# Score products of a conv-attention kernel on 32-row quarters of the array, in batches of up to four

## The chip, the cores and the metric

The kernel runs as one program on the 8 cores of one Trainium2 chip. The time is the device time of the slowest core in microseconds; the median of three runs of the kernel before is 405.58 us (404.66 to 406.05). Engines are named as the profile names them: PE (TensorE, matmuls), PEld (its weight loads), DVE (VectorE), ACT (ScalarE), POOL (GpSimd), SP (SyncE, which only issues DMAs here).

## What is computed

Cut to what matters here:

```
c1 = conv3x3(elu(x), W1) + b1;  c2 = conv3x3(c1, W2) + b2;  a, b = split(c2)
c3 = a * sigmoid(b)                        # f: 4096 tokens of 128 channels, 4 images
q, k, v = f@Wq + bq, f@Wk + bk, f@Wv + bv  # 4, 4 and 16 channels
dot = q k^T / 4 - 1e10 * (token n may not see m >= n)
p = exp(dot - max(dot));  attention = (p v) / sum(p)
x = x + c3 + (attention, 8 times) @ W3 + b3
# then linear attention over the tokens, and a mixture of 64 experts (top 8 tokens each)
```

Two cores share an image. Both compute its whole convolution and attention, and each the half of the channels that it has to give out.

## The kernel before

The 4096 tokens are cut into 8 groups of 512 (`GT`), each of 4 tiles of 128 (`NT`). A list of steps (`PLAN`, from `plan()`) is written out once, and every engine walks through it in that order and does its own part of each step. `conv_steps()` gives 288 steps of convolution products (96 for the first conv, 192 for the second; each three or six matmuls at L695) with the work of the other engines that belongs to them. `attention_steps()` gives the attention: for group g, `max` steps (one score tile of up to 512 keys for 128 queries, product at L769, its maximum taken by DVE at L1345), then `negmax`, `fold`, `foldhigh`, `foldq`, which bring the negative maximum of each query into the stationary rows beside q (`qm`), and then `exp` steps (one score tile of 128 keys for up to 512 queries, product at L791, exponential by ACT at L1126). 144 `max` and 136 `exp` steps are there in all; those on the diagonal get a mask added by a further product of an identity and a mask tile (L772, L794). While the `exp` steps of group g run, the `max` steps of group g+1 stand between them. `plan()` spreads the convolution steps between the attention steps by the costs in `SLACK`, so that the gated output `c3` of each group (step `gate`, POOL, L1667) is there when its `qkv` step is due. The last `gate` ends the convolution.

q and k are split in a high part (fp32r) and the rest. Each of the four 32-row quarters of `qst` and `kst` holds one of the four pairs of parts, in 4 rows of it, so that one product over all 128 rows sums them. ACT makes a full and a high copy of q and of k from the banks (L1097, L1102, L1107, L1108), and DVE subtracts by a column of constants (L1322, L1325). The folded maximum goes bank, DVE sum (L1366), ACT high part (L1116), DVE split (L1376). v is turned by four transposes of `kv` (L843).

Five PSUM banks (`RING_BANKS`; seven after the last `gate`) go round as a ring: each score tile, and each product of the steps `qkv`, `v`, `fold`, `mix`, `ct` and `gram`, takes the bank that has been free in the order of the list for longest, and PE waits there for the reader of what was in it (`ring_bank`). Conv products use banks 0 and 1, the value products bank 5. The value products (L818) of four `exp` steps are issued together after the `exp` step two further on (`BATCH`, `LAG`); each uses one of four column quarters of the array. `copy` (ACT, L1136) and `mix` (PE L832, DVE L1395 to L1402) finish a group.

## Time and profile before

| | us |
|---|---|
| median of three runs | 405.58 |
| the profiled execution, own time | 406.82 |
| its span, slowest core (core 3 of 401.1 to 404.8) | 404.8 |
| PE busy | 356.8 (88%) |
| PEld busy | 260.2 (64%) |
| DVE busy | 269.7 (67%) |
| ACT busy | 177.9 (44%) |
| POOL busy | 131.5 (32%) |
| granted clock of core 3, mean (1 is full speed) | 0.966 |

Busy time is the time in which an instruction of the engine was running; products overlap, so that the length of one matmul (0.40 us) is more than the time from its start to that of the next. An idle time in square brackets stands ahead of the instruction that ended it, with what released it. The stages of the span are, by the steps above: to about 76 us the start and convolution alone; to 241 us convolution with attention; from 241 us, the last `gate`, to 293 us attention alone, `exp` of group 6 with `max` of group 7; to 318.5 us the `exp` steps of group 7; then the linear attention, the choice of tokens and the experts.

### The profile page before, as it was taken

The page shows a single profiled execution, that of the slowest core. Times are in us where ns is not written, and L with a number is a line of the kernel's source. Part 1 is how long each engine was busy: PE and PEld are TensorE (multiplying, and loading weights), DVE is VectorE, ACT ScalarE, POOL GpSimd, SP SyncE. Part 2 cuts the span into 40 slices and gives each one's busy share as a digit, 9 for nine tenths or more (in the row PEclk, how much of TensorE's full clock was granted, in tenths as well). Part 3 has the DMA queues.
Part 4 walks back from the last instruction along what each step waited for, and adds up shares of the span by engine and source line. Part 5 has one row for each costly group of instructions (what it writes and reads, how often), then busy time and mean ns, then how long its engine had stood idle before and what let it go on. Part 6 is the DMA issues. An engine that isn't in the chain of part 4 may idle for free. (4 is left out here: it accounts for less than half of the span.)

```text
span 404.8 us, 6470 instructions; the slowest of 8 cores (401.1 to 404.8 us)
## 1 busy us (share of the span) xinstructions
PE 356.8 (88%) x2398; PEld 260.2 (64%) x2398; DVE 269.7 (67%) x608; ACT 177.9 (44%) x305; POOL 131.5 (32%) x147
## 2 busy tenths in 40 slices
PE   4656798899999999899999979989988868999986
PEld 2456788788988887786775755644634655385225
DVE  4999956584956957857958868979731367482023
ACT  2433416355425344444446536556577216931001
POOL 0464486777863343240230220200210026500000
PEclk9768799999999999999999999999999996999999
DMA  7710111100000000001000009709700091539952
GB/s 167 187 47 2 33 34 32 50 2 2 0 2 2 27 2 26 2 0 28 1 2 26 2 0 309 238 0 300 245 2 0 17 285 48 208 109 319 316 193 104
DMA packets 8031, 34.09 MB, mean 84 GB/s; under 512 B 1344, under 2 KB 1984, under 8 KB 4800
## 3 DMA queue, kind: packets, MB, share of 16 engines
q1 hardware_dynamic: 8000, 33.68, 26.7%
q8 instruction: 19, 0.31, 0.3%
q14 instruction: 12, 0.10, 0.1%
HBM read 32.62 MB, written 1.05 MB: 83 GB/s over the span
## 5 line engine op out<-in xcount | busy, mean ns | idle before, releaser
L1126 ACT ACTIVATE ex<-ps 128x512 f32<-128x512 f32 (+1 forms) x136 | 75.0, 586 | 63.4 <-PE ps L791 47.5
L695 PE MATMUL ps<-cp,w2s 128*128 128x256 f32 (+2 forms) x624 | 94.3, 288 | 4.5 <-issue 2.5
L1345 DVE TENSOR_REDUCE mpart<-ps 128x1 f32<-128x512 f32 (+2 forms) x144 | 86.1, 637 | 17.3 <-PE ps L769 16.8
L695 PEld LDWEIGHTS ps<-cp,w2s 128*128 128x128 f32 x624 | 85.3, 193 | 11.4 <-issue 6.0
L791 PE MATMUL ps<-qm,kst 128*128 128x512 f32 (+2 forms) x144 | 53.4, 400 | 3.7 <-DVE qm L1376 2.9
L769 PE MATMUL ps<-kst,qst 128*128 128x512 f32 (+2 forms) x144 | 56.3, 407 | 0.4 <-ACT ex L1126 0.3
L695 PE MATMUL ps<-xp,w1s 128*128 128x256 f32 (+1 forms) x252 | 40.7, 316 | 8.7 <-DVE xp L1281 7.1
L695 PEld LDWEIGHTS ps<-xp,w1s 128*128 128x128 f32 x252 | 36.7, 213 | 13.9 <-issue 7.9
L818 PE MATMUL ps<-ex,vs 128*17 128x512 f32 (+2 forms) x288 | 38.4, 562 | 3.5 <-ACT ex L1126 3.5
L791 PEld LDWEIGHTS ps<-qm,kst 128*128 128x128 f32 x144 | 26.4, 188 | 17.4 <-ACT ex L1126 8.5
L769 PEld LDWEIGHTS ps<-kst,qst 128*128 128x128 f32 x144 | 26.7, 189 | 16.1 <-ACT ex L1126 6.4
L1655 POOL TENSOR_TENSOR p<-p 128x256 f32<-128x256 f32 x24 | 21.3, 889 | 36.9 <-ACT p L1078 36.9
L1680 POOL TENSOR_SCALAR rs<-mv 128x4 f32<-128x4 f32 x8 | 1.8, 228 | 96.3 <-issue 86.4
L1078 ACT ACTIVATE p<-ps 128x512 f32<-128x512 f32 x24 | 14.3, 595 | 33.4 <-PE ps L695 29.2
L1667 POOL TENSOR_TENSOR c<-p 128x512 f32<-128x512 f32 x8 | 12.2, 1526 | 26.8 <-DVE p L1303 26.8
L1656 POOL TENSOR_TENSOR p<-p 128x256 f32<-128x256 f32 x24 | 19.4, 806 | 0.0
L1303 DVE SCALAR_TENSOR_TENSOR p<-ps,cols,p 128x512 f32<-128x512 f32 x16 | 11.9, 747 | 9.6 <-POOL p L1656 7.4
L408 POOL TENSOR_TENSOR z2t<-T 128x512 f32<-128x512 f32 x7 | 8.1, 1156 | 27.8 <-DVE T L1298 19.9
L1156 ACT ACTIVATE z<-T,rs 128x128 f32<-128x128 f32 x28 | 11.6, 485 | 7.2 <-DVE rs L1505 7.2
L818 PEld LDWEIGHTS ps<-ex,vs 128*17 128x17 f32 x288 | 5.0, 95 | 12.9 <-ACT ex L1126 7.6
L1281 DVE TENSOR_TENSOR xp<-zt,xp 128x1280 fp32r<-128x1280 f32 (+1 forms) x7 | 11.0, 1574 | 3.1 <-ACT xp L1069 3.1
L1384 DVE TENSOR_TENSOR xn<-ps,xn 128x512 f32<-128x512 f32 x8 | 5.5, 684 | 11.0 <-PE ps L843 11.0
(201 smaller groups left out, 602.3 us busy)
## 6 DMA issues: line engine op xcount, KB each, us to landing
wa<-in_f SPq DMA_DIRECT2D x15, 1024.0 KB, 12.0
late<-in_f SPq DMA_DIRECT2D x3, 1024.0 KB, 9.1
xn<-in_x_nat SPq DMA_DIRECT2D x8, 256.0 KB, 3.2
zt<-in_f SPq DMA_DIRECT2D x2, 1024.0 KB, 7.7
T<-in_f SPq DMA_DIRECT2D x2, 1024.0 KB, 8.3
xi<-in_x_cm SPq DMA_DIRECT2D x6, 320.0 KB, 3.0
T<-in_w SPq DMA_DIRECT2D x1, 1152.0 KB, 10.6
left<-in_f SPq DMA_DIRECT2D x1, 1024.0 KB, 8.7
```

Of the source, the lines that this page charges most:

```text
L695: mm = pe.matmul(acc[:, a, dst, :], w[:, wi, dy, form, lo:lo + C], x[:, xi_, src, form, :], start=(m == wi == xi_ == 0), stop=(m >= HALF - ...
L769: mm = pe.matmul(bank[:, 0:w], qst[:, g % 2, 128 * r:128 * r + 128], kst[:, GT * c:GT * c + w], start=True, stop=(c < g))
L791: mm = pe.matmul(bank[:, at:at + w], kst[:, 128 * i:128 * i + 128], qm[:, g % 2, q0:GT], start=True, stop=not diag)
L818: mm = pe.matmul(pvbank[QUAD * q:QUAD * q + VW, q0:GT], vs[:, i, :], e[:, at:at + w], start=(i < 4 and not (g == 0 and i > 0)), stop=(i >= ...
L1078: act.activation(mc, conv_bank((k, g, "sum")), ACT.Copy).then_inc(m_copied.sem, 1)
L1126: act.activation(ex[:, n % ESL, 0:w], ring(("exp", g, u))[:, 0:w], ACT.Exp).then_inc(e_out.sem, 1)
L1156: ins = act.activation(z2[:, 128 * tile:128 * tile + 128], T[:, tile, :], ACT.Identity, bias=rs[:, n % LS, 2, r:r + 1], scale=rs[:, n % LS ...
L1303: ins = dve.scalar_tensor_tensor(out=(sg if k == "c2b" else ya).rearrange("p (n a) -> p a n", a=2), in0=own, scalar=cols[:, col:col + 1], ...
L1345: dve.tensor_reduce(mpart[:, g % 2, r, c:c + 1], ring(st)[:, 0:w], AX.X, ALU.max).then_inc(smax.sem, 1)
L1655: pool_e.tensor_tensor(ms[:, 0:GT // 2], mc[:, 0:GT // 2], mc[:, GT // 2:], ALU.add)
L1656: pool_e.tensor_tensor(ms[:, GT // 2:], mc[:, 0:GT // 2], mc[:, GT // 2:], ALU.subtract).then_inc(m_added.sem, 1)
L1667: pool_e.tensor_tensor(c3[:, GT * g:GT * g + GT], ya, sg, ALU.mult).then_inc(c3_out.sem, 1)
```

## The change

Every quarter of `qst`, `kst` and `qm` now holds all four pairs of parts (16 rows), two rows for the maximum (high and low) and, in `kst`, high and low parts of four of the v channels: 26 rows (`ROWS`). A score product contracts over the rows of one quarter alone; score tile n of the list uses quarter n mod 4. The list is written in other order: two `exp` steps, then the `max` steps that belong to them, then the other steps, and no convolution step stands between them. `batches()` cuts what follows each other into batches of up to four tiles; the mask products of a batch and the value products come after it. One semaphore counts the products for maxima and one those for exponentials. q, k and the folded maximum are read by DVE from the bank and split there; the bank is held until DVE is done. `foldhigh` is gone. v is turned by products of `kst` and a selection of 16 columns (`vsel`). `mix` stands one slot earlier, right behind `copy` or a few convolution steps after it. `stack` (the DVE split of q and k) stands, from group 1 on, ahead of the next score step behind its `qkv`. The scale of q is applied to its weights once, at the start, with two more columns in `hb`.

```diff
 EPS = 1e-5
 BIG = 3e38
 SPLIT = 2
-VROW = DK + 1
+FROW = DK * SPLIT * SPLIT
+VROW = FROW + SPLIT
+VQ = DV // 4
+ROWS = VROW + SPLIT * VQ
...
 
+def masked(st):
+
+
+    return st[0] == "exp" and st[2] >= NT * st[1] or st[0] == "max" and st[3] == st[1]
+
+
+def batches(steps):
+
+
+    out, here = [], []
+    for st, after in zip(steps, steps[1:] + [("end",)]):
+        if st[0] in ("max", "exp"):
+            here.append(st)
+        kinds = [s[0] for s in here if masked(s)]
+        if here and (after[0] not in ("max", "exp") or len(here) == BATCH or after[0] in kinds and not masked(after)):
+            out.append(here)
+            here = []
+    return out
+
+
 def attention_steps():
 
 
     out = [("qkv", 0), ("stack", 0), ("v", 0), ("qkv", 1), ("stack", 1), ("v", 1)]
     out += [("max", 0, r, 0) for r in range(NT)]
-    out += [("negmax", 0), ("fold", 0), ("foldhigh", 0)]
+    out += [("negmax", 0), ("fold", 0)]
     out += [("foldq", 0)]
...
-            out += [("exp", g, u)] + steps
-            if g and u == COPY_AT:
+        for u in range(0, len(beside[g]), 2):
+            us = range(u, min(u + 2, len(beside[g])))
+            steps = [st for v in us for st in beside[g][v]]
+
+            stacks, values = ([st for st in waiting if st[0] == name] for name in ("stack", "v"))
+            late = [st for st in steps if st[0] in ("stack", "v") and ("qkv", st[1]) in steps]
+            late += [st for st in steps if st[0] == "v" and ("stack", st[1]) in waiting]
+            out += stacks + [st for st in steps if st[0] == "stack" and st not in late]
+            steps = values + [st for st in steps if st[0] != "stack" and st not in late]
+            waiting = late
+            out += [("exp", g, v) for v in us]
+            out += [st for st in steps if st[0] == "max"]
+            if g and COPY_AT in us:
                 out += [("copy", g - 1)]
+            out += [st for st in steps if st[0] != "max"]
     g = GROUPS - 1
     out += [("copy", g)]
     out += [("mix", g), ("stats", g), ("z", g), ("gram", g)]
...
         level = max(level, n) + max(rate, 0.0) * step
+        if after[0] in ("max", "exp"):
+            continue
         while n < len(conv) and n + 1 <= level:
             out.extend(conv[n])
             n += 1
...
 
-        readers = {"q": q_high, "k": k_high, "v": v_out, "fold": fold_sum, "mh0": t_half, "mh1": t_out,
+        readers = {"q": q_st, "k": k_st, "v": v_out, "fold": qm_out, "mh0": t_half, "mh1": t_out,
                    "ct": ct_out, "gram": gram_out, "zt": zt_out}
...
             def v_turn(g):
 
-                pe.wait_ge(k_val.sem, k_val.at(g))
-                turn(("v", g), kv)
+
+                pe.wait_ge(k_st.sem, k_st.at(g))
+                bank = ring_bank(("v", g))
+                for t in range(NT):
+                    at = GT * g + 128 * t
+                    mm = pe.matmul(bank[:, DV * t:DV * t + DV], kst[:, at:at + 128], vsel[:, :], start=True, stop=True)
+                mm.then_inc(mmm.sem, 1)
+
+            def rows_of(key):
+
+                first = QUAD * group_of_rows[key]
+                return slice(first, first + ROWS)
 
             def max_scores(g, r, c):
 
 
                 if r == 0 and c == 0:
                     pe.wait_ge(k_st.sem, k_st.at(g))
-                bank = ring_bank(("max", g, r, c))
+                bank, rows = ring_bank(("max", g, r, c)), rows_of(("max", g, r, c))
                 w = GT if c < g else 128 * (r + 1)
-                mm = pe.matmul(bank[:, 0:w], qst[:, g % 2, 128 * r:128 * r + 128], kst[:, GT * c:GT * c + w],
-                               start=True, stop=(c < g))
-                if c == g:
-                    mm = pe.matmul(bank[:, w - 128:w], identr[:, :], maskr[:, 0, :], start=False, stop=True)
-                mm.then_inc(smm.sem, 1)
...
                     pe.wait_ge(qm_out.sem, qm_out.at(g))
-                bank = ring_bank(("exp", g, u))
+                bank, rows = ring_bank(("exp", g, u)), rows_of(("exp", g, u))
                 at = 0
                 for i, _ in score_units(g)[u]:
-                    diag = i >= NT * g
-                    q0 = 128 * (i - NT * g) if diag else 0
+                    q0 = max(0, 128 * (i - NT * g))
                     w = GT - q0
-                    mm = pe.matmul(bank[:, at:at + w], kst[:, 128 * i:128 * i + 128], qm[:, g % 2, q0:GT],
-                                   start=True, stop=not diag)
-                    if diag:
-                        mm = pe.matmul(bank[:, at:at + 128], identr[:, :], maskr[:, 1, :], start=False, stop=True)
+
+                    mm = pe.matmul(bank[:, at:at + w], kst[rows, 128 * i:128 * i + 128], qm[rows, g % 2, q0:GT],
+                                   start=(at == 0), stop=(i < NT * g), skip_group_check=True)
                     at += w
-                mm.then_inc(smm.sem, 1)
+                if i < NT * g:
+                    mm.then_inc(sexp_ps.sem, 1)
...
+            closes = {tuple(b[-1]): b for b in batches(PLAN)}
             for st in PLAN:
                 if st[0] in stages:
                     stages[st[0]](*st[1:])
-
                 if st[0] == "exp":
                     late_values.append(st[1:])
-                full = late_values[:BATCH]
-                if st[0] == "exp" and len(late_values) >= BATCH + LAG and full[0][0] == full[-1][0]:
-                    values(full[0][0], [u for _, u in full])
-                    del late_values[:BATCH]
+                if st in closes:
+                    for key in closes[st]:
+                        if masked(key):
+                            (mask_exp if key[0] == "exp" else mask_max)(*key[1:3])
+                    full = late_values[:BATCH]
+                    if len(late_values) >= BATCH + LAG and full[0][0] == full[-1][0]:
+                        values(full[0][0], [u for _, u in full])
+                        del late_values[:BATCH]
                 if st[0] == "copy":
...
 
                 act.wait_ge(mmm.sem, mmm.at(midx[("q", g)]))
-
-                if g >= 2:
-                    act.wait_ge(qm_out.sem, qm_out.at(g - 2))
-                act.activation(qv[:, g % 2, :], ring(("q", g)), ACT.Identity, scale=0.25,
-                               bias=hb[:, 1:2]).then_inc(q_val.sem, 1)
-
                 if g:
                     act.wait_ge(q_st.sem, q_st.at(g - 1))
-                act.activation(qh[:, :], ring(("q", g)), ACT.Identity, scale=0.25,
-                               bias=hb[:, 1:2]).then_inc(q_high.sem, 1)
+                act.activation(qh[:, :], ring(("q", g)), ACT.Identity, scale=con[:, K_NQ:K_NQ + 1],
+                               bias=hb[:, 0:1]).then_inc(q_high.sem, 1)
                 act.wait_ge(mmm.sem, mmm.at(midx[("k", g)]))
                 if g:
                     act.wait_ge(k_st.sem, k_st.at(g - 1))
-                act.activation(kv[:, :], ring(("k", g)), ACT.Identity, bias=cols[:, 4:5]).then_inc(k_val.sem, 1)
-                act.activation(kh[:, :], ring(("k", g)), ACT.Identity, bias=cols[:, 4:5]).then_inc(k_high.sem, 1)
-
-            def foldhigh(g):
-
-                act.wait_ge(fold_sum.sem, fold_sum.at(g))
-
-                if g:
-                    act.wait_ge(qm_out.sem, qm_out.at(g - 1))
-                act.activation(fh[:, :], qv[:, g % 2, :], ACT.Copy).then_inc(fold_high.sem, 1)
+                act.activation(kh[:, :], ring(("k", g)), ACT.Identity, scale=con[:, K_NK:K_NK + 1],
+                               bias=hb[:, 2:3]).then_inc(k_high.sem, 1)
...
+                dve.tensor_tensor(hb[:, 2:3], cols[:, 4:5], con[:, K_NK:K_NK + 1], ALU.mult)
+                dve.tensor_scalar(hb[:, 0:1], cols[:, 3:4], con[:, K_NQ:K_NQ + 1], 0.25, ALU.mult, ALU.mult)
                 dve.tensor_scalar(hb[:, 1:2], cols[:, 3:4], 0.25, None, ALU.mult).then_inc(s_set, 1)
                 dve.wait_ge(s_set, 1)
 
...
 
                 dve.wait_ge(q_high.sem, q_high.at(g))
-                k = sidx[("max", (g - 2) % GROUPS, NT - 1, (g - 2) % GROUPS)]
 
                 if g >= 2:
-                    dve.wait_ge(smm.sem, smm.at(k))
-                dve.scalar_tensor_tensor(out=qst[:, g % 2, :], in0=qh[:, :].bitcast(F32), scalar=con[:, K_NQ:K_NQ + 1],
-                                         in1=qv[:, g % 2, :], op0=ALU.mult, op1=ALU.add).then_inc(q_st.sem, 1)
+                    dve.wait_ge(smax_ps.sem, smax_ps.at(xidx[("max", g - 2, NT - 1, g - 2)]))
+                dve.scalar_tensor_tensor(out=qst[:, g % 2, :], in0=ring(("q", g)), scalar=hb[:, 1:2],
+                                         in1=qh[:, :].bitcast(F32), op0=ALU.add, op1=ALU.subtract).then_inc(q_st.sem, 1)
                 dve.wait_ge(k_high.sem, k_high.at(g))
-                dve.scalar_tensor_tensor(out=kst[:, GT * g:GT * g + GT], in0=kh[:, :].bitcast(F32),
-                                         scalar=con[:, K_NK:K_NK + 1], in1=kv[:, :], op0=ALU.mult,
-                                         op1=ALU.add).then_inc(k_st.sem, 1)
+                dve.scalar_tensor_tensor(out=kst[:, GT * g:GT * g + GT], in0=ring(("k", g)), scalar=cols[:, 4:5],
+                                         in1=kh[:, :].bitcast(F32), op0=ALU.add, op1=ALU.subtract).then_inc(k_st.sem, 1)
 
             def v(g):
...
                     dve.wait_ge(dg_out.sem, dg_out.at(g - 1))
-                dve.tensor_reduce(nm[:, :], mpart[:, g % 2, :, 0:g + 1], AX.X, ALU.max,
+                dve.tensor_reduce(nm[:, :], mpart[:, g % 2, :, 0:g + 1], AX.X, ALU.max, negate=True)
+                dve.tensor_reduce(nmh[:, :], mpart[:, g % 2, :, 0:g + 1], AX.X, ALU.max,
                                   negate=True).then_inc(nm_out.sem, 1)
                 dve.wait_ge(nm_out.sem, nm_out.at(g))
                 k = midx[("fold", (g - 1) % GROUPS)]
                 if g:
                     dve.wait_ge(mmm.sem, mmm.at(k))
-                dve.tensor_copy(dg[:, :, DK:QUAD + DK + 1:QUAD],
-                                nm[:, :].unsqueeze(2).broadcast_to([128, NT, 2])).then_inc(dg_out.sem, 1)
-
-            def fold(g):
+
+                split = dg[:, :, :].rearrange("p t (q n) -> p t q n", n=QUAD)
+                high = nmh[:, :].bitcast(F32).unsqueeze(2).broadcast_to([128, NT, 4])
+                dve.tensor_copy(split[:, :, :, FROW], high)
+                dve.tensor_tensor(split[:, :, :, FROW + 1], nm[:, :].unsqueeze(2).broadcast_to([128, NT, 4]), high,
+                                  ALU.subtract).then_inc(dg_out.sem, 1)
+
+            def foldq(g):
 
                 dve.wait_ge(mmm.sem, mmm.at(midx[("fold", g)]))
-                dve.tensor_tensor(qv[:, g % 2, :], ring(("fold", g)), qv[:, g % 2, :], ALU.add).then_inc(fold_sum.sem, 1)
-
-            def foldq(g):
-
-                dve.wait_ge(fold_high.sem, fold_high.at(g))
-
-                h = (g - 2) % GROUPS
-                k = sidx[("exp", h, len(score_units(h)) - 1)]
                 if g >= 2:
-                    dve.wait_ge(smm.sem, smm.at(k))
-                dve.scalar_tensor_tensor(out=qm[:, g % 2, :], in0=fh[:, :].bitcast(F32), scalar=con[:, K_NQ:K_NQ + 1],
-                                         in1=qv[:, g % 2, :], op0=ALU.mult, op1=ALU.add).then_inc(qm_out.sem, 1)
+                    dve.wait_ge(sexp_ps.sem, sexp_ps.at(eidx[("exp", g - 2, len(score_units(g - 2)) - 1)]))
+                dve.tensor_tensor(qm[:, g % 2, :], ring(("fold", g)), qst[:, g % 2, :].bitcast(F32),
+                                  ALU.add).then_inc(qm_out.sem, 1)
```

Left out: the buffers that go (`qv`, `kv`, `fh`) and come (`vsel`, `nmh`), the place of the first conv's weight sums, the names of the semaphores, `mask_max` and `mask_exp` (which issue the mask products as before), one ACT copy that fills `vsel`, and the layout of `wqkv` and the biases on the host.

## Rows read from the trace of the kernel before

**Rows 1.** Windows: stage, length, busy us (instructions) of PE, PEld, DVE, ACT, POOL, PEclk, DMA share, GB/s
```profile
76.50:116.90 40.40, 38.70 (x291) 35.57 (x292) 27.86 (x46) 17.37 (x26) 29.58 (x28) 1.00 0.01 1
116.90:241.20 124.30, 120.17 (x825) 93.15 (x823) 92.38 (x216) 58.59 (x101) 37.18 (x42) 1.00 0.03 9
241.20:293.00 51.80, 47.70 (x272) 27.85 (x270) 44.98 (x107) 30.11 (x56) 6.35 (x7) 1.00 0.67 214
293.00:318.50 25.50, 21.57 (x132) 9.75 (x132) 5.17 (x23) 18.16 (x35) 1.26 (x2) 1.00 0.00 1
```

**Rows 2.** Groups of instructions by line and shape: whole run, busy us, mean ns, idle before
```profile
L1345 DVE TENSOR_REDUCE mpart<-ps 128x1 f32<-128x512 f32 x120 | 77.0, 682 | 17.2 <-PE ps L769 16.8
...
L769 PE MATMUL ps<-kst,qst 128*128 128x512 f32 x120 | 48.9, 424 | 0.3 <-ACT ex L1126 0.3
L791 PE MATMUL ps<-qm,kst 128*128 128x512 f32 x120 | 47.0, 417 | 3.7 <-DVE qm L1376 2.9 <-DVE mpart L1345 0.4 <-DVE T L1402 0.2
...
L772 PE MATMUL ps<-maskr,identr 128*128 128x128 f32 x32 | 7.5, 235 | 0.0
```

**Rows 3.** Timeline of PE, conv and score products alternating: start us, length us
```profile
185.28 0.53 PE L695 MATMUL ps<-cp,w2s 128*128 128x256 f32 x3
185.64 0.40 PE L769 MATMUL ps<-kst,qst 128*128 128x512 f32 x1
185.88 0.40 PE L791 MATMUL ps<-qm,kst 128*128 128x512 f32 x1
186.11 0.52 PE L695 MATMUL ps<-cp,w2s 128*128 128x256 f32 x3
```

**Rows 4.** Timeline of PE, full fp32 products and a quartet of value products in four column quarters
```profile
179.51 1.02 PE L753 MATMUL ps<-c,wqs 128*128 128x512 f32 x2
180.37 1.02 PE L755 MATMUL ps<-c,wqs 128*128 128x512 f32 x2
...
181.46 0.52 PE L695 MATMUL ps<-cp,w2s 128*128 128x256 f32 x3
181.91 1.03 PE L818 MATMUL ps<-ex,vs 128*17 128x512 f32 x8
182.88 0.63 PE L695 MATMUL ps<-cp,w2s 128*128 128x256 f32 x3
```

**Rows 5.** Timeline of the weight loads (PEld): a quartet's eight, and two of 128 columns
```profile
293.73 0.13 PEld L818 LDWEIGHTS ps<-ex,vs 128*17 128x17 f32 x8 [0.37 <-ACT ex L1126]
...
314.26 0.19 PEld L791 LDWEIGHTS ps<-qm,kst 128*128 128x128 f32 x1
...
314.37 0.19 PEld L794 LDWEIGHTS ps<-maskr,identr 128*128 128x128 f32 x1
```

**Rows 6.** Timeline of DVE, eight maxima without a gap
```profile
272.23 4.86 DVE L1345 TENSOR_REDUCE mpart<-ps 128x1 f32<-128x512 f32 x8
```

**Rows 7.** Waits of the score products for a bank: us in total, times, longest
```profile
PEld ps L769 <- ACT ex L1126: 6.4, 8, 0.9
PEld ps L769 <- DVE mpart L1345: 6.4, 10, 0.9
```

**Rows 8.** Timeline of the last group: one round of four exponentials and a quartet
```profile
301.85 2.07 ACT L1126 ACTIVATE ex<-ps 128x512 f32<-128x512 f32 x4 [0.59 <-PE ps L791]
302.99 1.05 PE L818 MATMUL ps<-ex,vs 128*17 128x512 f32 x8 [0.48 <-ACT ex L1126]
```

**Rows 9.** Timeline of DVE and ACT, the last fold of the maximum
```profile
289.44 0.19 DVE L1354 TENSOR_REDUCE nm<-mpart 128x4 f32<-128x32 f32 x1
...
290.83 0.69 DVE L1366 TENSOR_TENSOR qv<-ps,qv 128x512 f32<-128x512 f32 x1 [0.58 <-PE ps L843]
...
291.61 0.62 ACT L1116 ACTIVATE fh<-qv 128x512 fp32r<-128x512 f32 x1
...
292.27 0.75 DVE L1376 SCALAR_TENSOR_TENSOR qm<-fh,con,qv 128x512 fp32r<-128x512 f32 x1 [0.75 <-ACT fh L1116]
```

**Rows 10.** Timeline of PE, the first q product
```profile
59.45 1.12 PE L753 MATMUL ps<-c,wqs 128*128 128x512 f32 x2 [0.69 <-DVE hb L1258]
```

More of the change, by code:

```diff
@@ L164, in attention_steps @@
             beside[h][u].append(st)
[L165 removed]
+        for n, name in enumerate(("negmax", "fold", "foldq")):
             u = min(int(len(beside[g - 1]) * MAX_END) + FOLD_STEP * n, len(beside[g - 1]) - 1)
             beside[g - 1][u].append((name, g))
+    waiting = []
     for g in range(GROUPS):
[L169 to L171 removed]
+        for u in range(0, len(beside[g]), 2):
[10 more added lines that the diff above has]
+            if g and COPY_AT in us:
                 out += [("copy", g - 1)]
+            out += [st for st in steps if st[0] != "max"]
     g = GROUPS - 1
@@ L242, in plan @@
     at, n, level = 0.0, 0, 0.0
-    for st in att:
+    for st, after in zip(att, att[1:] + [("end",)]):
         must = max([k for a, k in due if a <= at], default=0)
@@ L1462, in _ @@
                       "low_x": low_x, "low_c": low_c, "pixels": pixels, "stack": stack, "max": maxima,
-                      "negmax": negmax, "fold": fold, "foldq": foldq,
+                      "negmax": negmax, "foldq": foldq,
                       "mix": mix, "ct": ct, "v": v, "stats": stats, "z": z, "gram": gram}
@@ L1738 @@
     con[DV::QUAD, K_DEN] = 1.0
-    con[:, K_NQ] = np.where(i // QUAD % SPLIT == 1, -1.0, 0.0)
-    con[:, K_NK] = np.where(i // QUAD // SPLIT == 1, -1.0, 0.0)
+    row, quad = i % QUAD, i // QUAD
+    con[:, K_NQ] = np.where(row < FROW, row // DK % SPLIT, 0)
+    con[:, K_NK] = np.where(row < FROW, row // DK // SPLIT, (row >= VROW + VQ) & (row < ROWS))
+    for k in range(SPLIT * VQ):
+        con[VROW + k::QUAD, K_SEL:K_SEL + DV] = np.eye(DV)[k % VQ::VQ]
     con[:, K_POW:K_POW + NT] = -0.5
```

71 lines of the change are left out of this document (44 added, 27 removed).

## The prediction

> **What bounds the kernel now.** I read the windows first [rows 1]. From 76.5 to 241.2 us PE is busy for 158.9 of 164.7 us and DVE for 120.2: PE is the bound, and what it saves there can shorten the stage. From the last gate at 241.2 us to 293 us PE is busy for 47.7 and DVE for 45.0 of 51.8 us: two engines stand near their limit, and relief on PE runs into DVE after at most 6.8 us. From 293 to 318.5 us ACT's exponentials and the value products take turns; behind that come the linear attention and the experts, whose steps the change leaves as they are. The clock was 1.00, the higher of its two levels (2.4 GHz), in all four stages.
>
> Then the prices. In the groups of instructions [rows 2] a full score product lasts some 0.42 us, but that overlaps the next; the price of one is the step from start to start in the timeline, 0.23 us, and three conv products take 0.36 us [rows 3]. 280 score tiles cost PE some 60 us. A maximum costs DVE 0.61 us (eight in 4.86) [rows 6], an exponential ACT 0.52 us (four in 2.07) [rows 8].
>
> **The change, part by part.**
>
> *Quarters.* What four products in four row quarters cost is in no row. The nearest thing is the quartet of value products in four column quarters [rows 4]. A full fp32 product goes as two instructions and takes 0.86 us from start to start; four in four quarters, eight instructions, take 0.97 us and not 3.44. So they do run side by side, and 0.11 us is left over for going back to full products. In front, the quartet starts 0.09 us later than the 0.36 us of the three conv products ahead of it would have it. I take 0.20 us for going in and out of quarters. Four tiles side by side then cost 0.23 + 0.20 = 0.43 us where they cost 0.92.
>
> *Weights.* A quartet's eight loads of 17 columns lie in 0.13 us altogether, so loads for different quarters overlap; but loads of 128 columns follow each other at 0.11 us [rows 5], and those are the ones the score tiles need. If they overlap in quarters too, nothing is added; if not, 0.11 us for each tile after the first. I take the middle, 0.055 us, since one row speaks for either end. A batch of four then saves 0.32 us (ends 0.49 and 0.16), one of three 0.15, one of two nothing; a lone tile loses 0.20 if full products stand on both sides and nothing if it follows a batch, and I take nothing.
>
> *How many.* The order written out by the code has 90 batches: 54 of four, 5 of three, 18 of two, 13 of one. Six of four and one of three belong to the last group, where PE waits anyway. By stage: until the fourth gate (116.9 us) 3 of four, 1.0 us; to the last gate 25 of four and 3 of three, 8.5 us; from there to 293 us 20 of four and 1 of three, 6.6 us. The 64 mask products stay full ones [rows 2] and only stand behind their batch.
>
> *Banks.* A batch wants four of the five ring banks at once. If one bank is spare, its fourth tile takes the bank of the third tile of the batch before, which is free only when DVE has taken its first maximum: some 0.5 us for the product and 0.61 us for the maximum [rows 6], more where other DVE work stands in between. Three conv steps (1.1 us) or value products (0.97 us) mostly stand between batches. Today such waits of L769 sum to 12.8 us of the weight loader's time over the whole run [rows 7]. PE issues in order, so what is queued behind such a wait, conv and value products and with them ACT and POOL, waits too. I bound it from nothing to 0.5 us a batch and take 0.1 us, since conv and values cover it: 2.5 us to the last gate.
>
> *Stack.* `stack` now stands right behind `qkv`, in which two products take 1.7 us [rows 4] and ACT's copy of k some 0.7 more; DVE waits there in front of the maxima. That is at most 2 us of DVE for each of six groups; PE covers it while convolution is left, and I charge 1.0 us ahead of the last gate and 0.5 us behind it.
>
> *After the last gate.* PE's 6.6 us meet DVE at 45.0 us [rows 1]. DVE loses 0.69 us a group (L1366), and gains a second `negmax` (0.19 us, L1354) and one small subtraction [rows 9]. No convolution is left to smooth it. I take 3.5 us, less the 0.5 above: 3.0.
>
> *The fold.* DVE sum, ACT part, DVE split run from 290.83 to 293.02 us [rows 9]. One DVE sum from the bank of 0.69 us takes their place, 0.4 us later for the added small operations: ends at 291.9. The first products of group 7 wait for it, so 1.1 us lie on the path there. In earlier groups other products cover it, and nothing is counted.
>
> *ACT* loses three copies of 0.6 to 0.7 us a group, some 16 us in all. It is not the bound to 293 us (58.6 of 124.3 and 30.1 of 51.8 busy [rows 1]): nothing. `mix` earlier loses cover of a score product or two, 0.2 us in the last groups: nothing seen. v turned by four products instead of four transposes: same loads, nothing.
>
> *Start.* PE waits 0.69 us for the last of the setup on DVE [rows 10]; three more small operations stand ahead of it: 0.4 us lost. If that wait were gone, they would cost nothing.
>
> *Last group.* One round is 0.59 + 2.07 = 2.66 us [rows 8]: two exponentials (1.04), value products behind them (0.97), then the first product of the next four until its exponential starts (0.5). Of the four score products only the first is in this loop, so quarters save nothing here. Everything later moves with it; the early expert weights are long in by then. SP's loads (x at `foldq`) keep their order.
>
> **Sum**: 1.0 + (8.5 - 2.5 - 1.0) + 3.0 + 1.1 - 0.4 = 9.7 us. The profiled execution took 406.8 us (span 404.8 and 2.0 around it), so 397.1 of its like; it stands 1.2 us above the median of the runs, so 395.9, say 396 us.
>
> **The pages.** The trace has no row quarters to price. For them the Trainium skill, "TensorE: Matmul & The Clock Gate", section "Measured speedup vs the span model", gives 3.07 times for four row tiles of 512 columns. By that page, as an estimate, a batch of four would cost 0.92 / 3.07 = 0.30 us and the 25 batches to the last gate would save 15.5 us where I count 8.5. That figure of the Trainium skill lies between my forecast and the first rival, and no run here shows it yet.
>
> **The rivals.**
>
> *Quarters nearly free.* Loads overlap and nothing is paid for going in and out: a batch of four costs 0.23 us, saves 0.69, one of three 0.46, one of two 0.23. To the last gate, with its 10 batches of two, that is 17.3 + 1.4 + 2.3 = 21.0, less 3.5 for banks and stack; before 116.9 us 2.3; behind the last gate DVE caps it at 6; with 0.7 of fold and start 26.5 us: 379 us. For it: the eight loads in 0.13 us. Against: the 0.09 and 0.11 us around each quartet. Chance 0.20.
>
> *Banks, the slower side.* The fourth tile's wait is the place: DVE's list has operations of 0.7 to 1.4 us between maxima, and a batch asks for its banks all at once where the kernel before asked for one at a time with 0.36 us of conv between. Without any such wait the change gains 9.7 + 2.5 = 12.2 us. At 0.35 us for each of the 48 batches of four ahead of the last group the waits cost 16.8: 4.6 us more than before, 410 us. It decides from 0.25 us a batch. For it: both rows of waits [rows 7] name DVE and ACT already, and DVE is 87% busy behind the last gate. Against: 0.9 us was the longest such wait. Chance 0.17.
>
> The Trainium skill, "TensorEngine Tiling (Array Packing)", section "PSUM Bottleneck", says the same in general: tiling speeds up the products but not the emptying of PSUM, which can become the bound.
>
> *Quarters one after another.* The change doesn't do what it says: each tile still takes 0.23 us and 81 batches pay 0.20 us, 16 us in all, less 0.7: 421 us. Against: the quartet. Chance 0.06.
>
> *DVE and POOL hold it.* Early on the conv's own chain through POOL (29.6 of 40.4 us busy [rows 1]) and later DVE take back all that PE saves, and only the fold's 1.1 us and a little more stays: 404 us. Chance 0.12, two thirds of it faster.
>
> **Numbers.** The forecast has 0.45, with a range of its own of 388 to 402. A measurement of this kernel tells some 0.3% (1.2 us) from no change. Faster: 0.45 + 0.20 + 0.08 = 0.73; same 0.04; slower 0.23. The range from 380 to 411 leaves out the quarters one after another, half of the nearly free ones and the tail of the banks.
>
> **What would show it.** Right: in the timeline the four products of a batch start within 0.2 us of each other, and conv follows 0.4 to 0.5 us after the first; PE's busy time falls, by the windows, and DVE rises above 90% behind the last gate; the round of 2.66 us stays. Wrong: starts 0.23 us apart (no side by side); starts spread with waits on L1345 or L1126 within a batch (banks); PE idle in the conv stage ahead of L695 with POOL or DVE named; or the qm of group 7 reached later than before.

## The result, and the profile after

The changed kernel takes 467.0 us (median of 4 runs, 465.69 to 470.99), the kernel before beside it 405.36: 1.152 times, with an interval of 1.148 to 1.155. I had forecast 396 and a range up to 411. The profiled execution took 470.99 us of its own. Ratios and their intervals, here and below, use fast executions alone: in some executions of any kernel the cores of one die run some per cent longer at a lower clock, and these are left out.

From the page of the kernel after, the first lines and the slices:

```profile
span 468.9 us, 6452 instructions; the slowest of 8 cores (456.8 to 468.9 us)
## 1 busy us (share of the span) xinstructions
PE 394.4 (84%) x2398; PEld 259.5 (55%) x2398; DVE 271.2 (58%) x619; ACT 165.1 (35%) x282; POOL 128.2 (27%) x147
...
PE   4555988959988979978999987998997798799986
...
PEclk9788989969989599998898565757559589999999
```

DVE has 271.2 us of work where it had 269.7, ACT 12.8 us less, PE the same number of matmuls. But PE is busy for 394.4 us and not 356.8, and the row of the clock shows digits of 5 to 7 from about 258 to 375 us, with one 9 among them. The digits are tenths of full speed: in those slices the engine runs at the lower of its two levels (1.2 GHz) for half of the time or all of it.

The windows of the kernel after, cut at its own second, fourth and last gate and at the last two copies, answer to [rows 1]; the columns are the same. The two stretches of 40 us stand for the best and the worst of it:

```profile
79.80:124.80 45.00, 39.25 (x276) 35.72 (x277) 26.06 (x39) 12.79 (x17) 27.92 (x27) 0.89 0.00 1
124.80:292.10 167.30, 149.43 (x843) 101.52 (x841) 96.59 (x237) 54.27 (x93) 34.97 (x43) 0.82 0.02 7
292.10:357.40 65.30, 60.76 (x277) 25.80 (x277) 42.61 (x100) 28.66 (x54) 6.30 (x7) 0.64 0.50 169
357.40:385.00 27.60, 21.26 (x122) 6.81 (x122) 5.04 (x22) 15.92 (x31) 1.26 (x2) 0.69 0.00 1
...
180.00:220.00 40.00, 35.48 (x231) 24.17 (x230) 26.28 (x64) 15.86 (x27) 10.14 (x13) 0.99 0.05 14
...
300.00:340.00 40.00, 37.27 (x174) 15.52 (x174) 29.57 (x67) 17.16 (x34) 2.54 (x3) 0.64 0.54 176
```

From the fourth to the last gate the stage takes 167.3 us where it took 124.3, with a clock of 0.82 where it was 1.00. From the last gate to the next copy it is 65.3 us, clock 0.64, where it was 53.7 (241.2 to 294.9 us). DVE, which I had expected above 90% there, is busy for 65%: PE at half speed is the bound.

Do the quarters do what they say? Timeline of the kernel after: a batch of two with the mask product behind it, and then three rounds of the last group and its last four tiles:

```profile
203.71 0.38 PE L843 MATMUL ps<-qm,kst 26*128 26x256 f32 x1
...
203.72 0.49 PE L815 MATMUL ps<-kst,qst 26*128 26x512 f32 x1
204.13 0.33 PE L854 MATMUL ps<-maskr,identr 128*128 128x128 f32 x1
...
359.12 0.51 PE L843 MATMUL ps<-qm,kst 26*128 26x512 f32 x4
...
361.87 0.19 PEld L843 LDWEIGHTS ps<-qm,kst 26*128 26x128 f32 x4 [0.85 <-ACT ex L1178]
361.87 0.51 PE L843 MATMUL ps<-qm,kst 26*128 26x512 f32 x4
...
363.53 1.91 PE L879 MATMUL ps<-ex,vs 128*17 128x512 f32 x8 [1.15 <-ACT ex L1178]
365.37 0.29 PEld L843 LDWEIGHTS ps<-qm,kst 26*128 26x128 f32 x4 [1.69 <-ACT ex L1178]
365.37 0.80 PE L843 MATMUL ps<-qm,kst 26*128 26x512 f32 x4
...
369.18 0.80 PE L843 MATMUL ps<-qm,kst 26*128 26x512 f32 x4
...
381.68 0.50 PE L843 MATMUL ps<-qm,kst 26*128 26x512 f32 x4
...
382.11 0.66 PE L854 MATMUL ps<-maskr,identr 128*128 128x128 f32 x4
```

They do. Two products start 0.01 us apart and what follows starts 0.42 us after the first. At 361.87 us four of them, with their four weight loads in 0.19 us altogether, last 0.51 us, and at 381.68 us what follows four of them starts after 0.43 us. That was the hope of the change, and it is real. The Trainium skill, "TensorE: Matmul & The Clock Gate", section "Measured speedup vs the span model", has four row tiles 3.07 times faster than in a row; by the rows here it is 0.92 / 0.43, or 2.1 times, since going in and out of quarters is paid too.

The same lines show what goes wrong. At 363.53 us a quartet of value products takes 1.91 us where it took 1.05 [rows 8]: the clock has fallen. The next four score products last 0.80 us, and a round of the last group (365.37 less 361.87 is 3.50, then 3.81: 369.18 less 365.37) no longer takes 2.66 us [rows 8]. Rounds at full clock still do: 361.87 less 359.12 is 2.75.

### The profile page after: what moved, and what is told of

It is laid out like the page before. It is cut to its first block and busy times, and to the rows that moved or that the text cites. A ratio compares the mean times of both kernels' runs of the same rounds, so it can differ in the third digit from the quotient of the medians.

```text
span 468.9 us, 6452 instructions; the slowest of 8 cores (456.8 to 468.9 us)
## 1 busy us (share of the span) xinstructions
PE 394.4 (84%) x2398; PEld 259.5 (55%) x2398; DVE 271.2 (58%) x619; ACT 165.1 (35%) x282; POOL 128.2 (27%) x147
## 3 DMA queue, kind: packets, MB, share of 16 engines
HBM read 32.63 MB, written 1.05 MB: 72 GB/s over the span
## 5 line engine op out<-in xcount | busy, mean ns | idle before, releaser
L1178 ACT ACTIVATE ex<-ps 128x512 f32<-128x512 f32 (+1 forms) x136 | 71.4, 587 | 93.9 <-PE ps L843 72.0
L815 PE MATMUL ps<-kst,qst 26*128 26x512 f32 (+2 forms) x144 | 53.3, 598 | 7.3 <-ACT ex L1178 2.7
L879 PE MATMUL ps<-ex,vs 128*17 128x512 f32 (+2 forms) x288 | 53.5, 779 | 5.7 <-ACT ex L1178 5.5
L843 PE MATMUL ps<-qm,kst 26*128 26x512 f32 (+2 forms) x144 | 43.4, 592 | 12.2 <-DVE qm L1425 8.2
L815 PEld LDWEIGHTS ps<-kst,qst 26*128 26x128 f32 x144 | 21.4, 234 | 38.0 <-issue 11.8
L843 PEld LDWEIGHTS ps<-qm,kst 26*128 26x128 f32 x144 | 18.1, 233 | 37.7 <-DVE mpart L1397 9.8
L1444 DVE TENSOR_SCALAR rd<-ps 128x2 f32<-128x2 f32 x16 | 2.5, 154 | 28.9 <-PE ps L893 28.9
L1716 POOL TENSOR_TENSOR c<-p 128x512 f32<-128x512 f32 x8 | 10.4, 1301 | 29.4 <-DVE p L1358 29.4
L912 PE MATMUL ps<-zr 128*128 128x128 f32 x64 | 11.7, 341 | 4.4 <-DVE zr L1470 4.4
L912 PEld LDWEIGHTS ps<-zr 128*128 128x128 f32 x64 | 10.2, 243 | 8.6 <-DVE zr L1470 6.9
```

What stands on the lines that cost most here:

```text
L815: mm = pe.matmul(bank[:, 0:w], qst[rows, g % 2, 128 * r:128 * r + 128], kst[rows, GT * c:GT * c + w], start=True, stop=(c < g), skip_group ...
L843: mm = pe.matmul(bank[:, at:at + w], kst[rows, 128 * i:128 * i + 128], qm[rows, g % 2, q0:GT], start=(at == 0), stop=(i < NT * g), skip_gr ...
L879: mm = pe.matmul(pvbank[QUAD * q:QUAD * q + VW, q0:GT], vs[:, i, :], e[:, at:at + w], start=(i < 4 and not (g == 0 and i > 0)), stop=(i >= ...
L912: mm = pe.matmul(bank[:, 0:C], zr[:, r, :], zr[:, r, :], start=(r == 0), stop=(r == NT - 1))
L1178: act.activation(ex[:, n % ESL, 0:w], ring(("exp", g, u))[:, 0:w], ACT.Exp).then_inc(e_out.sem, 1)
```

## The experiments

The trace leaves three candidates. **Quarters**: something about products over 26 rows lets the clock fall. **Order**: the new list leaves PE without work at some waits. And the rival (C in the expectations), that both are one thing: PE has less to do or waits more, and an idle PE loses its clock. I built the corners: either order of the list, either height of the product. Each kernel is compared by its ratio to the kernel before that ran beside it; where two of them are set against each other in us, it is the difference of their ratios times 406 us.

### The new order with products over all 128 rows, and the other corners

`full_rows` keeps everything of the change except the height of the score products. All four quarters hold the same rows, so the sum is four times as large; the weights and bias of q take another factor 1/4 and the maximum a factor 0.25:

```diff
-                first = QUAD * group_of_rows[key]
-                return slice(first, first + ROWS)
+                return slice(0, 128)
```

> Order, batches and DVE splits of the changed kernel, but each score product contracts over all 128 rows (q, its bias and the folded maximum are scaled by a quarter more, since the four quarters hold the same pairs). Theory A (26-row products are what lowers the granted clock, and the clock is the loss): the clock of the attention stages is back at 0.97 to 1.00 and the time is 398 to 412 us. Theory B (the order and the bank waits of batches are the loss): 440 us or more, at whatever clock. Theory C (PE has less to do in quarters and its idle time lowers the clock): as A, 398 to 412.

Measured: 436.57 us, 1.074 (1.070 to 1.078), clock 0.948 to 0.960. No theory had this: it lies between the 412 us of A and C and the 440 of B.

`one_quarter` is the change with every score product in quarter 0, so that none run side by side and PE has as much to do as before:

```diff
-        group_of_rows = {k: n % 4 for n, k in enumerate(score_order)}
+        group_of_rows = {k: 0 for n, k in enumerate(score_order)}
```

> As the changed kernel, but every score tile uses quarter 0, so that the 26-row products of a batch go one after another and PE is busy with them for as long as with full ones. A: the clock falls as in the changed kernel or more, 467 to 520 us. B: about the changed kernel, 467 to 480. C: the clock comes back with the busy time, and the time is that of full_rows.

Measured: 514.07 us, 1.263 (1.256 to 1.271), clock 0.789 to 0.825.

`old_order` keeps the quarters and puts the list back: one `exp` step, then what stands beside it, convolution between any two steps, `mix` in its old place. Two steps are not quite where the kernel before has them: `stack` stands directly behind `qkv`, and `foldq` behind `fold`:

```diff
-        for u in range(0, len(beside[g]), 2):
...
-            out += [("exp", g, v) for v in us]
-            out += [st for st in steps if st[0] == "max"]
...
+        for u, steps in enumerate(beside[g]):
+            out += [("exp", g, u)] + steps
...
-        if after[0] in ("max", "exp"):
-            continue
```

> Quarters n mod 4 as in the changed kernel, but score tiles stand one at a time between convolution steps as in the kernel before (stack right behind qkv, foldq right behind fold, for the banks that DVE now reads). Few quarter products meet side by side. A: the clock falls in the late groups, where convolution is gone, and less ahead of them; 440 to 480 us. B: the order was the loss, so 400 to 410 us. C: PE has as much to do as before, 400 to 410.

Measured: 478.15 us, 1.177 (1.173 to 1.181), clock 0.817 to 0.869.

`old_order_full` makes both edits:

> Both undone: order of the kernel before and products over all 128 rows; what is left of the change are the splits of q, k and the maximum straight from the banks, v by a selection, and three ACT copies less a group. All theories: clock 0.97, and 402 to 406 us; the splits alone gain 0 to 3 us.

Measured: 399.86 us, 0.983 (0.979 to 0.987), clock 0.965 to 0.987. What is left of the change in it is the splitting straight from the banks, with fewer ACT copies, v by a selection, the places of `stack` and `foldq`, and value products that go out where a batch closes. It beats both kernels, by more than the 0 to 3 us that I had expected.

The stretch from the first `gate` to the last `copy` holds the same work in all of them. Its window for the kernel before, `old_order_full`, `full_rows`, the kernel after, `old_order` and `one_quarter`, each from its own trace:

```profile
57.50:318.00 260.50, 243.70 (x1630) 180.31 (x1628) 183.26 (x403) 131.81 (x229) 88.78 (x92) 1.00 0.16 51
```

```profile
58.40:313.00 254.60, 243.03 (x1628) 181.50 (x1628) 181.20 (x414) 120.39 (x203) 84.48 (x92) 0.99 0.16 52
```

```profile
57.10:350.70 293.60, 258.78 (x1628) 188.48 (x1628) 183.56 (x414) 117.92 (x204) 84.21 (x92) 0.95 0.13 44
```

```profile
59.00:385.00 326.00, 287.95 (x1628) 184.55 (x1628) 183.68 (x414) 118.49 (x203) 83.97 (x92) 0.79 0.12 40
```

```profile
56.00:390.70 334.70, 319.66 (x1638) 198.29 (x1637) 182.47 (x414) 120.67 (x205) 81.24 (x92) 0.78 0.11 39
```

```profile
55.80:423.40 367.60, 343.25 (x1628) 229.52 (x1628) 184.62 (x414) 118.77 (x204) 84.10 (x92) 0.74 0.11 35
```

The two causes come apart in the first two columns, length and PE's busy time. The new order alone (third line against second) adds 39.0 us, of which 23.2 are idle time of PE (34.8 against 11.6) and 15.8 busy. Quarters on top of it (fourth against third) add 32.4 us, of which 29.2 are busy time and 3.2 idle. Quarters in the old order add 80.1 us, 76.6 of them busy. So the order costs waits and some clock; quarters cost slow products and hardly a wait. The change is the sum of both: 71.4 us over `old_order_full`. In whole times it is 37 us for the order (1.074 less 0.983) and 32 for the quarters (1.152 less 1.074). This split holds for this path alone: taken the other way, quarters cost 79 us in the old order (1.177 less 0.983), and the new order then gains 10 (1.177 less 1.152), since the quarters meet side by side only in it.

`one_quarter` decides against the rival. Its windows around a fall of the clock and late in the run, and its timeline of PE there:

```profile
254.00:256.00 2.00, 2.00 (x13) 0.74 (x12) 1.88 (x3) 1.75 (x3) 0.00 (x0) 1.00 0.02 7
256.00:258.00 2.00, 2.00 (x11) 1.16 (x7) 1.99 (x4) 1.02 (x2) 0.00 (x0) 0.94 0.00 0
258.00:260.00 2.00, 2.00 (x11) 0.44 (x9) 1.43 (x3) 1.15 (x3) 0.00 (x0) 0.50 0.00 0
...
312.00:320.00 8.00, 8.00 (x24) 4.28 (x24) 3.86 (x7) 2.81 (x6) 0.00 (x0) 0.50 0.99 313
320.00:330.00 10.00, 10.00 (x33) 4.56 (x31) 5.87 (x17) 3.26 (x6) 2.50 (x3) 0.50 0.23 91
```

```profile
319.40 1.05 PE L815 MATMUL ps<-kst,qst 26*128 26x512 f32 x2
320.25 1.05 PE L843 MATMUL ps<-qm,kst 26*128 26x512 f32 x2
321.11 0.62 PE L815 MATMUL ps<-kst,qst 26*128 26x512 f32 x1
321.66 1.91 PE L879 MATMUL ps<-ex,vs 128*17 128x512 f32 x8
```

PE is busy for all of the last 18 us and stays at 0.50. Nor does the fall need a gap: from 254 to 260 us PE is busy throughout while the clock goes from 1.00 to 0.50, and so it is in `old_order`, whose core 0 falls from 1.00 (176 to 179 us) to 0.50 (182 to 185). A PE with enough to do doesn't keep its clock when much of what it does are products over 26 rows.

### Can the clock be bought back, and is it the data?

`quarters_fill` is the kernel after with 90 full 128x512 products more, one ahead of each batch; what they leave in the bank is overwritten:

```diff
+            def fill(key, bank, weights, moving):
+
+                if key in opens:
+                    pe.matmul(bank[:, 0:GT], weights, moving, start=True, stop=True, skip_group_check=True)
```

> The changed kernel with 90 more products, one full 128-row product of 512 columns ahead of the first tile of each batch, into that tile's bank, which the tile's own product then overwrites. It computes the same and gives PE some 21 us more to do. A (26-row products lower the clock, and the clock is what costs): more full products between them bring the clock back at least in part, from 0.84 to 0.87 to over 0.90, and the time falls in spite of the added work, 420 to 455 us. If the clock had nothing to do with what the products cover, the time rises by up to 21 us, 467 to 488.

Measured: 479.18 us, 1.174 (1.168 to 1.180), clock 0.881 to 0.901. I missed. The clock rose from between 0.835 and 0.865 in the kernel after to about 0.89, but 90 products at 0.23 us are 21 us of work, and the time rose by 9 (1.174 less 1.152): they gave back some 12 us of clock and cost 21.

`half_rows_old` is `old_order` with two halves of 64 rows in place of four quarters (q scaled by 0.125, the maximum by 0.5):

```diff
-                first = QUAD * group_of_rows[key]
-                return slice(first, first + ROWS)
+                first = 2 * QUAD * (group_of_rows[key] % 2)
+                return slice(first, first + 2 * QUAD)
```

> The order of the kernel before (as old_order), products over 64 rows, two quarters (q and the folded maximum scaled by a half). A: the clock lies between that of 128 rows (0.97 to 0.99) and of 26 rows (0.82 to 0.87), the time between 400 and 478 us, 405 to 450. If only the going in and out of quarters lowered the clock, it is that of old_order, about 478.

Measured: 431.07 us, 1.059 (1.052 to 1.066), clock 0.949 to 0.975. As expected, and it splits the 79 us that quarters cost in the old order: at 64 rows the clock is nearly kept, and the loss is 31 us, mostly for going in and out, since a lone tile between convolution products takes 0.43 us and not 0.23. Core 0 shows that part alone: it ran at 1.00 from 60 to 360 us but for 0.91 at 280 to 300, and its span, 421.1 us, is 26 us above the 395 around which the cores of `old_order_full` end (392.7 to 397.5). The other 48 us come at 26 rows, with the clock.

`half_rows_new` is the same edit in the new order:

> New order and batches as in the changed kernel, products over 64 rows, two side by side. Work saved on PE against full_rows (436.6 us): some 0.26 us a batch of four, 12 us in all at full clock. A: the clock is 0.92 to 0.95, between 0.955 of full_rows and 0.855, and the time between 425 and 445 us. If the clock stayed at full_rows' level, 425 to 430.

Measured: 448.23 us, 1.082 (1.073 to 1.091), clock 0.901 to 0.949: a little above the expectation. Halves side by side gain nothing over full products in the same order (448.2 against 436.6 us; the ratios, 1.082 and 1.074, are to the kernel before on different chips, 413.96 and 406.27 us), with the clock again somewhat lower.

`zero_quarters` is `old_order_full` (128 rows) with q and the maximum zero in three of the four quarters, so that only the 26 rows of one quarter still hold anything:

```diff
+    wqkv[:, 0, 1:], bias[0, 1:] = 0.0, 0.0
```

> Order of the kernel before, products over all 128 rows, but q and the folded maximum are zero in three of the four quarters, so that only 26 rows carry other than zeros. If the rows that a product covers count for the clock, it stays at 0.97 to 0.98 and the time is that of old_order_full, 398 to 402 us. If what counts is the values that move in them, the clock falls as in old_order, and the time is over 420.

Measured: 407.97 us beside 413.96 for the kernel before (another chip), 0.985 (0.978 to 0.991), clock 0.931 to 0.983. The same as `old_order_full` at 0.983. The lower means of the clock come from other stages: from 80 to 320 us, with the score products in it, all eight cores of the profiled execution are at 1.00, and four of them at 0.76 to 0.81 from 340 us on. The four others end at 393.3 to 396.9 us, where the cores of `old_order_full` end at 392.7 to 397.5. What the rows hold makes no difference that can be measured here; over which rows the product goes does.

`quarters_last` is `old_order_full` with quarters for the last group's `exp` steps alone (ACT scales their input by 4):

```diff
-                return slice(0, 128)
+                return slice(first, first + ROWS) if key[:2] == ("exp", GROUPS - 1) else slice(0, 128)
```

> As old_order_full (399.9 us), but the exp products of the last group alone go in quarters (ACT multiplies by four in its exponential). PE waits for ACT in that group anyway, so their shorter time saves nothing there. A: the granted clock falls in the last group and stays 1.00 before it; a round of four exponentials goes from 2.2 to 2.7 us up to 3.8 us, and the time rises by 5 to 10 us, 405 to 410. If rows of the products have nothing to do with the clock: 399 to 401 us.

Measured: 408.84 us, 0.982 (0.970 to 0.994). I missed: no loss in the median. The time decides little, though. The kernel before took 413.96 us beside it, where it takes 405.4 to 407.6 on the other chips, and the interval is wide. The profiled execution, 404.60 us, stands 4.7 us above the median of `old_order_full`, and core 6 sets it. Windows on core 5:

```profile
290.00:295.00 5.00, 3.25 (x29) 1.61 (x32) 3.03 (x16) 3.63 (x8) 0.04 (x1) 1.00 0.02 5
295.00:300.00 5.00, 4.03 (x24) 0.67 (x22) 0.00 (x0) 3.65 (x8) 1.23 (x2) 0.71 0.00 0
300.00:305.00 5.00, 3.94 (x20) 0.60 (x20) 0.00 (x0) 3.75 (x8) 0.00 (x0) 0.50 0.00 0
305.00:310.00 5.00, 4.58 (x29) 2.30 (x26) 1.72 (x5) 2.67 (x6) 0.00 (x0) 0.77 0.00 0
```

Cores 5 and 6 fell to 0.50 within the last group; the other six stayed at 1.00 and core 6, the slowest, ended at 402.6 us against 392.0 to 396.4 of those six. The cores of `old_order_full` and `zero_quarters` are all at 1.00 from 285 to 315 us, so the fall comes with the quarters; but the same program keeps or loses its clock from core to core. Whether some 5 us are lost stays open.

### What of the order costs time

`full_conv_between` is `full_rows` with convolution steps allowed between all steps again, `full_conv_apart` is `old_order_full` with them kept out:

```diff
-        if after[0] in ("max", "exp"):
-            continue
```

> As full_rows (new order of the attention steps, full products), but convolution steps stand between all steps again, as in the kernel before. full_rows was 36.7 us slower than old_order_full. D (convolution kept out of the batches is what leaves PE without work in the chains over DVE): 400 to 412 us. E (the new order of the attention steps themselves, foldq, stack and mix right ahead of their users): 420 us or more.

> As old_order_full (399.9 us), but convolution steps may not stand ahead of a score step, as in the changed kernel. D: 425 us or more. E: 400 to 410 us.

Measured: 418.91 us, 1.028 (1.024 to 1.031), and 408.89 us, 1.004 (1.002 to 1.005). Convolution kept out (D) and the new list of attention steps (E) each hold a part. On `old_order_full` the first costs 8 us, the second 18, and both together 37, which is 11 more than their sum. What I had written down for D was missed twice; E had `full_conv_apart` right and `full_conv_between` by a hair not (418.91 for 420 or more). What both do together shows in the timeline of `full_rows`:

```profile
91.14 1.33 PE L731 MATMUL ps<-cp,w2s 128*128 128x256 f32 x9
...
93.82 0.75 DVE L1358 SCALAR_TENSOR_TENSOR p<-ps,cols,p 128x512 f32<-128x512 f32 x1 [1.29 <-POOL p L1705]
94.48 1.62 DVE L1367 TENSOR_TENSOR cp<-z2t,cp 128x1024 fp32r<-128x1024 f32 x1
...
96.03 0.94 DVE L1507 TENSOR_SCALAR p<-p 128x512 f32<-128x512 f32 x1
...
96.89 0.68 DVE L1425 SCALAR_TENSOR_TENSOR qm<-ps,qst 128x512 fp32r<-128x512 f32 x1
...
97.62 1.22 PE L843 MATMUL ps<-qm,kst 128*128 128x512 f32 x3 [5.16 <-DVE qm L1425]
```

The fold product was done at 91.4 us, but DVE walks the list too and has three convolution chores ahead of `foldq`, the first of which waits for POOL. PE's next step is an `exp`, with no convolution product in between: it stands still for 5.16 us. The two parts are not alike in this. PE's waits for qm over the whole run are 9.5 us in `full_rows`, 5.6 in `full_conv_between` (the longest 2.6), 0.2 in `full_conv_apart` and none in `old_order_full`. So the new list opens the wait: in it the exponentials of groups 1 to 5 stand directly behind their `foldq`, where the old list has one or two `max` steps in between. Convolution kept out makes the wait longer, but does not open it alone. The second wait, for zr, is 7.7 us in `full_rows` and 1.9 in `old_order_full`; its cause is not separated.

And then PE pays twice. The windows of the same kernel around it:

```profile
92.00:97.00 5.00, 0.47 (x4) 0.26 (x3) 3.71 (x5) 1.56 (x2) 5.00 (x5) 0.99 0.00 0
97.00:101.00 4.00, 3.38 (x10) 2.74 (x10) 1.95 (x4) 1.05 (x2) 1.78 (x2) 0.50 0.00 0
101.00:105.00 4.00, 4.00 (x22) 3.82 (x22) 2.88 (x6) 0.62 (x2) 0.00 (x0) 0.66 0.00 0
```

Behind the idle time, full products run at 0.50 until after 101 us. The waits of PE in the kernel after, from 57 to 380 us, have the same wait on top (us in total, times, longest), where the longest wait for qm had been 1.1 us:

```profile
PE ps L843 <- DVE qm L1425: 8.2, 6, 5.2
...
PE ps L815 <- ACT ex L1178: 2.7, 4, 0.9
PE ps L789 <- POOL c L1716: 2.5, 1, 2.5
...
PE ps L843 <- DVE qst L1376: 2.1, 1, 2.1
...
PE ps L843 <- DVE mpart L1397: 1.3, 4, 0.4
```

The Trainium skill, "TensorE: Matmul & The Clock Gate", section "What's actually happening", has the clock follow how busy PE has been: half rate when idle, full rate when busy. This case has both sides of it. `full_rows` agrees, with 0.50 behind 5.16 idle us; `one_quarter` does not, with 0.50 in 18 us without a gap. There the measurement decides.

### Why the best version is faster

One number changed in the kernel before, `before_lag4`:

```diff
-LAG = 2
+LAG = 4
```

> The kernel before with one number changed: in a group's loop the product with the values follows four exps late instead of two. Theory F (3 of the 6.4 us that the best version gains over the kernel before come from the last group, where the values came late enough that ScalarE's exps run without gaps): the round of four exps in the last group goes from 2.66 to about 2.26 us, the stretch from the sixteenth to the last product goes from 23.1 to about 20.1 us, and the time is 0.99 to 0.995 of before. Rival G (the gain comes from the splits of q, k and the maximum taken straight from the banks, or from other parts of the change): the round stays at 2.6 us or more and the time is 0.998 to 1.005 of before.

Measured: 409.46 us beside 406.2, 1.009 (1.007 to 1.011): slower, which neither theory had. PE's timeline in its last group:

```profile
305.30 1.05 PE L818 MATMUL ps<-ex,vs 128*17 128x512 f32 x8
306.28 1.19 PE L791 MATMUL ps<-qm,kst 128*128 128x512 f32 x4
307.40 1.05 PE L818 MATMUL ps<-ex,vs 128*17 128x512 f32 x8
```

The local half of the idea holds: a round is 2.10 us where it was 2.66 [rows 8], with PE and ACT both without a gap, and the last group takes 19.5 us from copy to copy where it took 23.1. But its last gate comes at 247.5 us and not at 241.2, and that takes back more. In `old_order_full` the last group takes 20.1 us by the same means, while its last gate comes at 239.7. Which of its other parts keeps the gate early I have not separated; nor do I know why later values delay it in `before_lag4`, except that the clock of that stretch is 0.98 there and 1.00 before. A kernel before with values late in the last group alone wasn't run.

## Why the prediction was wrong

**The clock**: the step that failed. I wrote "The clock was 1.00, the higher of its two levels (2.4 GHz), in all four stages" and let every product of the sum run at that, with no term and no rival for its falling. No row of before has a product over a quarter of the rows, so none could price it, and that was the reason to give it a rival. Quarters measured 32 us on top of the new order, 29.2 of them PE's busy time. In the stretch of the kernel after the mean is 0.79: with only two levels, 0.42 of 326 us, or 137 us, at the lower one. Were all that time product work, it would take 68 us less at the higher one: an upper bound for the clock as a whole, the part behind idle time included.

**The order**: the second step that failed. I had read that no convolution step stands between score steps, and had used it only to count batches. Of the fold I wrote "In earlier groups other products cover it, and nothing is counted". The cover was `max` and convolution products between `foldq` and the next exponential, and the change moves both away, while DVE's list still has convolution chores ahead of `foldq`. PE waited 8.2 us for qm in the kernel after and 2.9 before. The same holds for `stack`, where I charged DVE and not PE: PE waits for it too (2.1 us), because the bank that q leaves is freed by DVE now. The order measured 37 us. On PE both stood at nothing because other work covered them, and I had not asked whether the change leaves the cover in place.

**Quarters side by side**: right. 0.42 to 0.43 us for what takes 0.92, with loads that overlap (four in 0.19 us): the lower end of my two, 0.43 us, and not the 0.485 between them that I took. At full clock a batch saves more than I took; with the clock all of it is lost and some 32 us besides.

**Banks**: about right in size. Ahead of score products PE waits for ACT's ex for 2.7 us and for DVE's mpart for 1.3 in the largest rows, where I took 0.1 us a batch, 2.5 us to the last gate. That rival would have given 410 us, near the top of my range, and was not what happened. "DVE rises above 90% behind the last gate" was wrong: 65%.

**ACT**: 16 us predicted, 13.3 in the stretch (131.8 to 118.5), and off the path, as said. **Start**: 1.0 us where I took 0.4; PE waits 1.7 us for hb, not 0.69.

**The fold**: 1.1 us on the path ahead of group 7 could only be seen where the rest was undone. In `old_order_full` the last gate to the end of qm takes 50.2 us where it took 51.8: 1.6 us.

**The last group**: "the round of 2.66 us stays" was right at full clock (2.75) and wrong at half (3.81). I had also overlooked that value products go out where a batch closes, two exps later than before; at full clock that is worth 3.0 us (23.1 to 20.1) in `old_order_full`, nearly half of the 7 us that it gains.

**The rivals**: all four were about banks, engines and how well quarters overlap. The slower side was right as a direction only in the two with 0.23, and by mechanisms that the trace rules out: starts within 0.02 us exclude quarters one after another, and few waits on banks exclude the banks.

## What to carry to other kernels

When a change makes a matmul smaller in a way that the trace has no row for, give TensorE's clock a term of its own: here four products in the time of two cost more than they saved, because with products over 26 rows as its score work PE went at half speed for 137 of 326 us, part of it behind waits. When an order is rewritten, list each wait that the moved work had covered, and ask on every engine's list what stands ahead of the releaser. And build the corners of a change with several parts: the order lost 37 us with full products, quarters on top of it lost 32, and what was left gained 7.

## What the hardware showed that I had not expected

- TensorE went to its lower level while busy without a gap: 0.50 over 18 us of products over 26 rows mixed with value products (`one_quarter`), and the fall from 1.00 to 0.50 had no gap in front of it either. Over a run the clock was 0.965 to 0.987 with 128 rows, 0.949 to 0.975 with 64 and 0.817 to 0.869 with 26, all in the old order.
- Nothing but zeros in 102 of 128 rows changed nothing that could be measured (0.985 against 0.983 of before), and the clock of the stages with score products was 1.00.
- The same instructions on eight cores kept full speed on six and lost it on two (`quarters_last`).
- One idle stretch of 5.16 us was followed by over 4 us at 0.50 with PE busy again (`full_rows`), so a wait there cost more than its length.
